# Issuing the zeroing of the corner tables in the softplus steps of image 0 instead of in its first stage

## What was changed

The two transfers that zero the tables are no longer issued by `first_loads` in the group norm of image 0, but by SyncE at the start of the softplus steps of image 0, two stages later. Nothing else differs.

```diff
@@ layer0
             with ExitStack() as c2:
-                self.l0_convs(c2, b, gate, f, w_out, xw, dtw, first)
+                self.l0_convs(c2, b, gate, f, w_out, xw, dtw)
...
-                self.l0_steps(passes, xw, dtw, (hs, hc), (dA[0:2], dA[2:4]))
+                self.l0_steps(passes, xw, dtw, (hs, hc), (dA[0:2], dA[2:4]), self.zero_tables if first else None)
@@ l0_convs
             for t in range(CT):
                 sp.dma_start(X[:, t, :], src[:, t, :]).then_inc(x_loaded, 16)
             loads(sp)
-            if first:
-                self.zero_tables(sp)
@@ l0_steps
-    def l0_steps(self, passes, xw, dtw, ebufs, rbufs):
+    def l0_steps(self, passes, xw, dtw, ebufs, rbufs, begin):
...
         with Stage(nc) as block:
-            self.background(block, self.share["steps"])
+            self.background(block, self.share["steps"], first=begin)
```

More of the change, by code:

```diff
@@ L515, in _, with l0_convs @@
                         mm.then_inc(proj, 1)
-    def l0_convs(self, ctx, b, gate, f, w_out, xw, dtw, first):
+    def l0_convs(self, ctx, b, gate, f, w_out, xw, dtw):
         nc, io, PS, X = self.nc, self.io, self.PS, self.X
```

## The computation

```python
x = x + L0(_gn(x))   # 1x1 conv, pyramid of three scales, selective scans in both directions, gate, 1x1 conv
x = x + L1(_gn(x))   # attention, 8 heads over 1024 pixels
x = x + L2(_gn(x))   # deformable convolution: bilinear samples of a zero-padded image
x = x + L3(_gn(x))   # 20 power iterations of a 1024 x 1024 transfer matrix

def _dcnv3_core(x, offset, mask):              # the core of L2
    xpad = jnp.pad(x, ((0, 0), (PAD, PAD), (PAD, PAD), (0, 0)))
    ...
    v00 = g(y0i, x0i); v01 = g(y0i, x0i + 1); v10 = g(y0i + 1, x0i); v11 = g(y0i + 1, x0i + 1)
    samp = (v00 * (1 - wx) + v01 * wx) * (1 - wy) + (v10 * (1 - wx) + v11 * wx) * wy
```

## The kernel as it stood

| | |
|---|---|
| time, median of 3 runs | 14203.45 us (14203.05 to 14216.56) |
| the profiled execution's own time | 14197.43 us |
| its span | 14195.5 us |
| DVE busy | 10033.0 us (71%) |
| POOL busy | 9517.5 us (67%) |
| PE busy | 8487.1 us (60%) |
| ACT busy | 2933.0 us (21%) |
| mean granted TensorE clock | 0.776 |

### Profiler output for the unedited kernel

One profiled execution on the slowest core, in us unless ns is written; L12 is line 12 of the kernel. 1 busy time (PEld: TensorE's weight loads), 2 busy tenths in 40 slices (PEclk: granted clock), 3 DMA queues, 4 the chain that ended last, 5 costly groups with the idle time before them and its releaser, 6 DMA issues. The chain is left out here.

```text
span 14195.5 us, 99867 instructions
## 1 busy us (share of the span) xinstructions
PE 8487.1 (60%) x32544; PEld 4159.2 (29%) x32544; DVE 10033.0 (71%) x9864; ACT 2933.0 (21%) x4725; POOL 9517.5 (67%) x9221
## 2 busy tenths in 40 slices
PE   5783657346734666265734674466645567567777
PEld 3242224122413233132412232223322233233333
DVE  6756977598767976698758966697756977555543
ACT  2232113122212122121312131212202122001111
POOL 0005777777777777777777777777777667777740
PEclk7896778667866788577866787678877788888889
DMA  1012122311232123212231123212322113232210
GB/s 70 9 22 70 52 60 67 85 52 52 61 82 69 52 60 85 66 51 60 64 88 52 52 61 82 68 52 60 85 75 75 44 55 81 92 99 81 81 61 39
DMA packets 890426, 913.07 MB, mean 64 GB/s; under 512 B 692418, under 2 KB 702658, under 8 KB 880643
## 3 DMA queue, kind: packets, MB, share of 16 engines
q0 software_dynamic: 294912, 604.57, 15.2%
q1 hardware_dynamic: 594946, 301.65, 7.4%
HBM read 770.26 MB, written 135.28 MB: 64 GB/s over the span
## 5 line engine op out<-in xcount | busy, mean ns | idle before, releaser
L124 POOL DMA_INDIRECT gat<-corner_tables,idx x9216 | 9517.0, 1033 | 4149.1 <-issue 2773.8
L140 DVE TENSOR_TENSOR gat<-gat,wts 128x1152 f32<-128x1152 f32 x1024 | 1387.3, 1355 | 1658.2 <-DMA gat<-corner_tables,idx 1543.3
L144 DVE TENSOR_REDUCE dcn<-gat 128x32 f32<-128x1152 f32 x1024 | 2152.9, 2102 | 38.8
L766 PE MATMUL PS<-hc,ident 128*128 128x512 f32 (+2 forms) x4096 | 1989.2, 646 | 295.2 <-DVE hc L807 232.3
L830 DVE TENSOR_TENSOR_SCAN hs<-dA,PS 128x1024 f32<-128x1024 f32 x672 | 1532.2, 2280 | 46.6 <-ACT dA L783 18.6
L766 PEld LDWEIGHTS PS<-hc,ident 128*128 128x128 f32 x4096 | 1024.7, 283 | 931.1 <-issue 490.6
L1039 PE MATMUL PS<-ident,E 128*128 128x128 f32 x4096 | 613.0, 298 | 477.3 <-ACT ET L1108 246.9
L807 DVE TENSOR_TENSOR hc<-hs,PS 128x1024 f32<-128x1024 f32 x672 | 802.4, 1194 | 0.8 <-issue 0.8
L745 PE MATMUL PS<-bc1b,pick 96*128 96x512 bf16 x1024 | 406.3, 503 | 642.7 <-DVE hc L807 642.6
L1118 ACT ACTIVATE E<-PS,nmax 128x1024 f32<-128x1024 f32 x512 | 570.0, 1113 | 1022.6 <-DVE nmax L1175 808.4
L745 PE MATMUL PS<-bc1f,pick 96*128 96x512 bf16 x1024 | 403.1, 500 | 617.4 <-DVE hc L807 617.2
(11 more groups left out here) (241 smaller groups left out, 10840.2 us busy)
## 6 DMA issues: line engine op xcount, KB each, us to landing
gat<-corner_tables,idx POOLq DMA_INDIRECT x9216
corner_tables<-xp SPq DMA_DIRECT2D x1024, 64.0 KB, 2.2
D<-in_dist_dram SPq DMA_DIRECT2D x8, 4096.0 KB, 13.5
wqkv<-in_qkv_w_dram SPq DMA_DIRECT2D x8, 3072.0 KB, 11.2
corner_tables<-gat SPq DMA_DIRECT2D x1, 17280.0 KB, 54.9
X<-in_x_dram SPq DMA_DIRECT2D x32, 512.0 KB, 6.0
w_in<-in_in_w_dram SPq DMA_DIRECT2D x16, 1024.0 KB, 7.1
w_c<-in_c_w_dram SPq DMA_DIRECT2D x16, 1024.0 KB
```

The source lines that it names most:

```text
L124: nc.gpsimd.indirect_dma_start(bd.gat[n % self.NG][:, k * 4 * CG:(k + 1) * 4 * CG], None, bd.rows, bass.IndirectOffsetOnAxis(ap=bd.idx[:, ...
L140: nc.vector.tensor_tensor(v, v, wv, ALU.mult).then_inc(self.prod, 1)
L144: nc.vector.tensor_reduce(bd.dcn[m % 2][:, g * CG:(g + 1) * CG], gat[:].rearrange("p (k c) -> p c k", c=CG), AX.X, ALU.add).then_inc(self. ...
L766: mm = nc.tensor.matmul(PS[:, p.ybank(d, h), 0:p.hl], self.ident[:], src[:, j, h * p.hl:(h + 1) * p.hl], start=(c == 0 and j == 0), stop=( ...
```

## Measured

New time over old: 0.9979, so close to no change.

The kernel after the change takes 14175.17 us (median; 14160.65 to 14187.98 in 13 runs), the kernel before 14204.99 us in the same comparison (14191.83 to 14216.56 in 14 runs). The ratio is 0.9979, with a 95% interval of 0.9971 to 0.9987: 18 to 41 us faster, 29.8 us by the medians. One further execution after the change took 23772.72 us at a mean granted clock of 0.421, where the 13 others had 0.775 to 0.777; it is left out.

The account below looks back on a forecast made before the run. The prediction took SP's exposed wait at the barrier ending image 0's group norm to be on the path that sets the end: 14203.45 - 27.86 = 14175.6 us, range 14164 to 14187.

Parts of the forecast that it names:

- The convolutions would start at 27.88 us, 27.86 us earlier: End of image 0's group norm: DVE ends at 27.45 us, plus 0.43 us to the first convolution matmul, instead of 55.74.
- The small transfer waits for room behind the large one: Group norm of image 0: the second zeroing transfer's 40.35 us on SP's queue read as waiting for room.
- In the softplus steps SyncE would be held about 40 us: Softplus steps of image 0: SP held again, about 40 us and at most the large transfer's 54.9 us of landing.
- The hold ends before the softplus stage's barrier and adds nothing: Softplus steps of image 0: DVE works 85 us there without needing SP, so the hold adds nothing.
- The transfers' reads might slow DVE a little: Where the transfers now run: their reads could slow DVE a little, costing a few us.
- The strongest way to slower, TensorE's clock falling earlier against PE's work, with most of the convolutions at half the clock: Convolutions of image 0: some 40 us added, time about 14216 us; slower by over 0.2% given 0.04.
- 14175.6 us, a hair under 0.2%, so that scatter decides: Whole kernel: 0.196% less time; faster by over 0.2% given 0.43, within 0.2% given 0.53.

## Looking back

### Why the prediction held

**The main cause.** Before the change, SyncE issued two transfers to zero the tables at the end of its part of the first stage: one of 17,280 KB, and behind it one of 144 KB. The large one left the queue in 0.40 us:

```profile
14.52 0.40 SPq L277 DMA_DIRECT2D corner_tables<-gat  x1
```

The small one held SyncE for 40.35 us, from 14.96 to 55.31. A barrier of PE, ACT, DVE and SyncE closes the stage, DVE was done at 27.45, and PE began at 55.74. The change moves that hold to a stage in which DVE works for 85 us, so it disappears: the convolutions start at 28.20 us and the recurrence 27.76 us earlier. That is the measured 29.8 us (18 to 41) within its uncertainty. Two runs show that the hold is the cause: with the large transfer left in its old place and only the small one moved, the kernel took 14176.3 us, and with both in their old stage but issued by GpSimd, which stands in no barrier there, 14175.48 us. Both equal the changed kernel's 14175.17 us within their scatter. The converse was run too: with the zeroing done three times over in the softplus steps, SyncE came 35 us late to that stage's barrier, and all that follows in image 0 was 35 us late.

The steps of the prediction, point by point:

- *The convolutions would start at 27.88 us, 27.86 us earlier.* They start at 28.20, 27.54 earlier. The 0.32 us come from the image: DVE could begin on X at 17.05 us in one profile and at 16.68 in the other. The distance from DVE's end to PE's start was put at 0.43 us and measured 0.38.
- *The small transfer waits for room behind the large one.* That it waits behind the large one is right: with the small transfer elsewhere, SyncE arrived in time although the large one's bytes moved until 69.6 us. That it is room it waits for is not shown; the forecast needed only the hold.
- *In the softplus steps SyncE would be held about 40 us.* Mis-sized, at no cost: 30.31 us. Before, some 6 MB of loads of the image and the weights stood ahead of the zeroing; now nothing does, and the large transfer lands after 44.8 us instead of 54.9. In both cases the hold ends 14 us before the large transfer lands (55.31 against 69.42; 109.23 against 123.27).
- *The hold ends before the softplus stage's barrier and adds nothing.* Right, with 55.6 us to spare (109.23 to 164.86). Done twice over, the zeroing's last hold ended at 154.0 us and the recurrence started where it did; done three times over, it ended at 200.43 and the recurrence started 35.65 us late. The slack is what hides it.
- *The transfers' reads might slow DVE a little.* They did not: 84.22 us from DVE's first operation to the start of its last, with one round of zeroing and with two, and the same to 0.02 us with none in the stage (107.20 to 191.40, 84.20). Two runs without this traffic in the stage took 82.6 us, but there a group of TensorE's matmuls was shorter by 1.6 us at a higher granted clock; DVE's longest group of operations took 18.19 us in all of them.
- *The strongest way to slower, TensorE's clock falling earlier against PE's work, with most of the convolutions at half the clock.* It did not happen to the convolutions; a mild form came behind them, at no cost. The stretches of 20 us show it. Before:

```profile
100.00:120.00 20.00, 15.11 (x70) 7.90 (x69) 7.65 (x36) 12.30 (x30) 0.00 (x0) 1.00 0.00 1
```

and after:

```profile
60.00:80.00 20.00, 18.00 (x88) 12.56 (x86) 0.21 (x1) 4.95 (x11) 0.00 (x0) 1.00 0.03 13
80.00:100.00 20.00, 14.21 (x29) 4.70 (x28) 13.11 (x49) 10.75 (x26) 0.00 (x0) 0.79 1.02 410
```

(Columns: the stretch, its length, busy us of PE, PEld, DVE, ACT and POOL, granted clock, DMA share, GB/s.) The convolutions end at 106 us before and at 78 after, and in both the clock is still at 1.00 (2.4 GHz) there; it falls to 0.50 (1.2 GHz) only in the softplus steps. The stretch from the first convolution matmul to the first of the softplus steps took 50.55 us before and 50.32 after. In the softplus steps the two differ. Before, the clock stayed at 1.00 up to 123 us, 16 us behind DVE's first operation there, and was at 0.50 for the rest of the stage. After the change it fell for the rest of the stage at 95 us, again 16 us behind that operation, but it had been down for some 3 us from 88 us on as well, as stretches of 2 us show:

```profile
88.00:90.00 2.00, 2.00 (x4) 0.50 (x3) 1.36 (x4) 1.67 (x5) 0.00 (x0) 0.57 1.00 401
90.00:92.00 2.00, 2.00 (x4) 0.38 (x2) 2.00 (x7) 0.95 (x2) 0.00 (x0) 0.57 1.03 415
92.00:94.00 2.00, 0.50 (x2) 0.00 (x0) 2.00 (x7) 1.18 (x2) 0.00 (x0) 1.00 1.03 419
```

A group of eight matmuls took 5.32 us in it instead of 3.63. That cost nothing: the next matmuls started 16.63 us behind DVE's first operation, against 16.62 before. What brought the early dip is not shown.

- *14175.6 us, a hair under 0.2%, so that scatter decides.* The medians say 14175.17 us and 0.21%, on the other side of that bound by 0.01%; the interval (0.13 to 0.29%) covers it. The sum stood, its term of 27.86 us against the 27.54 to 28.02 us by which the operations of the first 700 us moved. That the total agrees to 0.4 us is luck, as executions of one kernel spread over 25 us. On which side of the bound the kernel lies, these runs do not settle.

The Trainium skill, "Perfetto Trace Analysis", section "DMA Instruction — HWDGE (DVE, Sync)", says that the profiled window of such a transfer includes the wait for the shared descriptor generator and its use, and leaves out the movement of the data. The trace agrees: the 17,280 KB transfer has a record of 0.40 us and lands after 54.9. By that rule the 40.35 us on the 144 KB transfer are waiting for the generator or using it, and not the movement of its data. The same section lets a transfer's own record run until its descriptors are all generated; no run here shows when those of the large transfer were, only that its record closed after 0.40 us and that the next one stayed open for 30 to 40 us. The cost stands on the record of the neighbour behind.

### What to carry to other kernels

Ask of every long issue on an engine's queue not what it moves but which barrier that engine must reach next; a small transfer behind a large one can hold its engine for most of the large one's time. Put it at the head of a stage that is longer than the hold, or on an engine outside the barrier, or let nothing follow the large one before the barrier: here each of the three gave about 28 us (27 to 30 by the medians). Read the gain from the gap between the last compute engine's end and the next stage's start, and check it against markers early in the trace, where scatter has had little time to add up: here they show 27.5 to 28.0 us within the first 700 us, and 25 to 36 us behind 10,000 us.

### What the runs showed of the hardware

- SyncE let go of a 17,280 KB transfer in 0.38 to 0.41 us in every run in which it issued one. The 144 KB transfer behind it was held 29.9 to 30.3 us with nothing ahead of the two, and 40.35 us with some 6 MB of loads ahead; in both cases the hold ended 14 us before the large one landed. At the 410 GB/s of these stretches, 14 us are an estimated 5.8 MB still to move when the small transfer is accepted.
- Issued by GpSimd, the same two transfers have records of 1.85 and 0.59 us, without a hold. The Trainium skill, "Trainium Kernel Development and Optimization", section "Key Constraints", says that transfers issued from different engines share the same DMA engines and interleave, so that only the issue time is saved. The run agrees: the time at the issuer went, and X, now sharing the DMA engines with the zeroing, was usable 2.4 us later (19.48 against 17.05 us).
- At over 400 GB/s of reads from SBUF, DVE's chain of softplus operations took the same time to 0.02 us as with no transfer at all in the kernel before (84.22 and 84.20 us).
- TensorE's granted clock falls from 1.00 to 0.50 at slightly different points of the same work. A group of eight matmuls that straddles the fall took 5.5 to 5.6 us in two runs and 7.16 us in the others, in which the clock had fallen before it, and that moved the end of an 84 us stage by 1.6 us.
